# Maxima of the wide attention: one product into four rows, spread by four ScalarE instructions

**Trace summary.** One profiled execution on the slowest core, in us unless ns is written; L12 is line 12 of the kernel. 1 busy time (PEld: TensorE's weight loads), 2 busy tenths in 40 slices (PEclk: granted clock), 3 DMA queues, 4 the chain that ended last, 5 costly groups with the idle time before them and its releaser, 6 DMA issues.

```text
span 205.3 us, 4352 instructions; the slowest of 8 cores (202.1 to 205.3 us)
## 1 busy us (share of the span) xinstructions
PE 180.2 (88%) x1695; PEld 121.1 (59%) x1695; DVE 141.8 (69%) x354; ACT 90.0 (44%) x183; POOL 85.3 (42%) x112
## 2 busy tenths in 40 slices
PE   5968588778899978999988779899999999999991
PEld 4467376354575456756966224345555668888991
DVE  7589734364977867887568764889888676726163
ACT  3028457233360174764442577866685710010000
POOL 8976322759922002000025049787778760000002
PEclk9999969889999999999999669999999999999997
DMA  5899995000000000000000000000000000000000
GB/s 87 244 207 291 353 347 187 0 0 5 0 3 3 0 0 5 0 0 3 3 3 0 0 0 3 0 0 2 5 0 0 3 0 0 3 0 0 0 3 26
DMA packets 2038, 9.17 MB, mean 45 GB/s; under 512 B 353, under 2 KB 866, under 8 KB 1762
## 3 DMA queue, kind: packets, MB, share of 16 engines
q1 hardware_dynamic: 2018, 8.89, 15.0%
HBM read 8.76 MB, written 0.13 MB: 43 GB/s over the span
## 4 chain that ended last, share of the span: by engine, by line
PE 70%; DVE 14%; ACT 8%; issue 3%; DMA 1%; POOL 1%; SPq 0%; POOLq 0%; DVEq 0%; ACTq 0%
PE PS L1015 7%; PE PS L899 6%; PE PS L889 4%; PE PS L505 4%; PE PS L465 3%; PE PS L420 3%; PE PS L890 3%; PE PS L609 3%; PE PS L1032 3%; PE PS L915 2%; DVE NMP L1559 2%; PE PS L514 2%; PE PS L871 2%; PE PS L436 2%; DVE NMW L1972 2%
## 5 line engine op out<-in xcount | busy, mean ns | idle before, releaser
L1340 POOL TENSOR_TENSOR SM<-SM,powm 128x1 f32<-128x1 f32 (+2 forms) x12 | 7.3, 611 | 54.2 <-DVE SM L1500 54.2
L1972 DVE TENSOR_REDUCE NMW<-PS 128x1 f16<-128x512 f32 x32 | 20.7, 686 | 7.0 <-PE PS L871 6.5
L1060 ACT ACTIVATE AREA<-PS,LN_LIFT 128x512 f32<-128x512 f32 (+1 forms) x24 | 14.6, 632 | 20.8 <-PE PS L469 13.6
L1279 ACT ACTIVATE AREA<-PS,LN_LIFT 128x512 f32<-128x512 f32 x32 | 20.4, 685 | 7.3 <-PE PS L890 4.3
L1467 POOL TENSOR_TENSOR VP<-VP,AREA 128x512 f32<-128x512 f32 x16 | 20.3, 1270 | 6.6 <-ACT AREA L1279 5.9
L420 PE MATMUL PS<-identb 128*128 128x128 bf16 x207 | 15.5, 231 | 2.7 <-POOL identb L1325 2.1
L1559 DVE TENSOR_REDUCE NMP<-PS 128x4 f16<-128x512 f32 (+2 forms) x24 | 14.3, 625 | 4.8 <-PE PS L437 4.7
L420 PEld LDWEIGHTS PS<-identb 128*128 128x128 bf16 x207 | 14.0, 105 | 4.0 <-POOL identb L1325 2.1
L899 PE MATMUL PS<-AREA,VX 128*64 128x256 f32 x128 | 15.5, 385 | 0.0
L1985 DVE RECIPROCAL V<-PS 128x256 f32<-128x256 f32 x8 | 14.1, 1758 | 1.1 <-PE PS L908 0.8
L889 PE MATMUL PS<-AREA,KHL 128*128 128x512 f16 x32 | 13.3, 416 | 1.6 <-ACT AREA L1272 1.5
(11 more groups left out here) (318 smaller groups left out, 424.2 us busy)
## 6 DMA issues: line engine op xcount, KB each, us to landing
W<-in_w SPq DMA_DIRECT2D x1, 3460.0 KB, 28.8
W<-in_w SPq DMA_DIRECT2D x1, 1888.0 KB, 19.8
AREA<-in_convrows SPq DMA_DIRECT2D x1, 768.0 KB, 12.6
AREA<-in_w SPq DMA_DIRECT2D x1, 512.0 KB, 7.2
R<-in_rows SPq DMA_DIRECT2D x1, 512.0 KB, 9.7
W<-in_w SPq DMA_DIRECT2D x1, 416.0 KB, 13.8
W<-in_w SPq DMA_DIRECT2D x1, 259.0 KB, 6.2
W<-in_w SPq DMA_DIRECT2D x1, 256.0 KB, 4.9
```

The source lines that it names most:

```text
L1060: f(PN[:, n % RING, 0:HG * nq], bank(4 + n % 2, 0, HG * nq), func, scale=scale, bias=bias).then_inc(*did("p"))
L1279: f(PX[:, c % 2, kt, :], bank(3 + (NK * c + kt) % 2), ACT.Exp, scale=float(XD) ** -0.5, bias=LN_LIFT[:]).then_inc(*did("px"))
L1972: v.tensor_reduce(NMW[:, c, m:m + 1], bank(1 + n % 2 if n else 3), AX.X, ALU.max, negate=True).then_inc(*did("xmax"))
```

**Timings so far.**

- time, median of 3 runs: 205.91 us (205.76 to 207.12)
- time of the profiled execution: 207.01 us
- its span, slowest core: 205.3 us
- spans of the eight cores: 202.1 to 205.3 us
- mean granted TensorE clock, slowest core: 0.962
- TensorE busy: 180.2 us (88%)
- VectorE busy: 141.8 us (69%)
- ScalarE busy: 90.0 us (44%)
- GpSimd busy: 85.3 us (42%)
- TensorE's share of the chain that ended last: 70%

**Computes.**

```python
def _L1_xattn_ref(x, context, ...):
    # DIM_HEAD = 64, HEADS = 16, x: (8, 256, 128), context: (8, 512, 128)
    xn = layer_norm(x, ln_g, ln_b)
    cn = layer_norm(context, cln_g, cln_b)
    q = (xn @ Wq).reshape(b, n, HEADS, DIM_HEAD).transpose(0, 2, 1, 3) * scale
    kv = cn @ Wkv
    k, v = (kv[..., :DIM_HEAD], kv[..., DIM_HEAD:])
    sim = jnp.einsum('bhid,bjd->bhij', q, k)
    attn = jax.nn.softmax(sim, axis=-1)
    out = jnp.einsum('bhij,bjd->bhid', attn, v)
    out = out.transpose(0, 2, 1, 3).reshape(b, n, INNER) @ Wo
    ...
```

**Modification.** One product of the four columns of maxima with the identity gives four rows of 128 in partitions 0 to 3. ScalarE writes each block of 128 columns of `QX` in partitions 0 to 3, scaled for each partition by a column of the identity, so that only row m is kept in block m; four rows of ones in `KHX` then add the four rows up. The product also moves ahead of the sums of the chunk before.

```diff
             def wide_row(c):

                 pe.wait_ge(sig["xmax"], 4 * c + 4)
-                for m in range(4):
-                    ins = mm(PS[0:1, 6, m * P:m * P + P], NMW[:, c, m:m + 1], ident16[:], start=True, stop=True)
-                ins.then_inc(sig["row_ps"], 1)
+                mm(PS[0:4, 6, 0:P], NMW[:, c, :], ident16[:], start=True, stop=True).then_inc(sig["row_ps"], 1)
...
                 if c:
                     wide_weigh(c - 1)
+                if c + 1 < NP:
+                    wide_row(c + 1)
                 if c:
                     wide_sums(c - 1)
-                if c + 1 < NP:
-                    wide_row(c + 1)
                 if c >= 2:
                     wide_out(c - 2)
...
             def wide_row(c):
                 act.wait_ge(sig["row_ps"], c + 1)
-                f(QX[0:1, c, :], PS[0:1, 6, :], ACT.Copy).then_inc(*did("row"))
+                for m in range(4):
+                    f(QX[0:4, c, m * P:m * P + P], PS[0:4, 6, 0:P], ACT.Identity, scale=ident[0:4, m:m + 1]).then_inc(
+                        *did("row" if m == 3 else None))
...
-            g_.memset(KHX[0:1, :], 1.0).then_inc(*did("wide_set"))
+            g_.memset(KHX[0:4, :], 1.0).then_inc(*did("wide_set"))
```

**Estimate beforehand.** Two loops, TensorE without gaps and VectorE waiting for its second maxima pair, were taken to set the 6.21 us chunk. Losses of 0.6 (steady), 1.0 (start) and 0.2 us (last) made +1.8, taken as +1.6: 207.5 us, range 205.7 to 209.6.

**Effect.** Change in run time: +0.92%.

The changed kernel takes 208.66 us (median; 207.73 to 209.81), the kernel before, measured beside it, 206.51 us. The ratio is 1.0092 with a 95% interval of 1.0050 to 1.0134: slower by 0.9%, some 1.9 us.

The account below looks back on a forecast made before the run.

Parts of the forecast that it names:

- a sum of +1.6 us: Whole kernel: losses of 0.6, 1.0 and about 0.2 us make +1.8, less some that VectorE's loop can swallow in chunk 2.
- TensorE's work alone buys nothing in a steady chunk: Steady chunks of 6.21 us: shorter TensorE work alone, three of four products removed, can buy almost nothing.
- VectorE's single wait of 0.57 us: Steady chunk: VectorE waits only for its second pair of maxima, 0.57 us, about that pair's latency once the banks are free.
- The four blocks: ScalarE's four blocks of 128 columns: 0.31 us each overlapped, 1.25 for four, 0.65 more than one row of 512.
- The steady chunk: Five or six steady chunks: scores start near 154.3 instead of 154.19, about 0.1 us lost each, 0.6 us in all.
- a pure gain that starts ScalarE sooner: Transposition of the maxima moved ahead of the sums: it starts about 0.2 us sooner.
- VectorE's loop with its wait for the maxima: One of two loops said to set the 6.21 us rhythm; VectorE waits only for its second pair of maxima, 0.57 us.
- The start of the stage: First two chunks, where nothing hides the added ScalarE time: 0.35 + 0.65 = 1.0 us lost.
- the term of chunk 1: Chunk 1's copy, in the chain and starting when ScalarE comes free at 122.62: 0.65 us lost.
- The last chunk: Last chunk, which has no maxima to wait for: about 0.2 us lost.
- The other side: Blocks pipeline at 0.22 us, TensorE sets the rhythm, eight chunks regain 0.23 us each: 204.1 us; faster by over 1%: 0.05.

**Why the prediction was right in the outcome and wrong in one step.**

The prediction was a small loss: 207.5 us in a range of 205.7 to 209.6, from a sum of +1.6 us. Measured were 208.66 us against 206.51, ratio 1.0092 (1.0050 to 1.0134), about +1.9 us.

**The main cause.** ScalarE writes four blocks of 128 columns in 1.11 us where it made one copy of 512 in 0.59 us, and at the start of the stage, in chunks 0 and 1, nothing hides it. 1.5 of the stage's 2.0 us lie there. With the four blocks replaced by one copy of 4x512 (which leaves out the selection of the rows), all else as in the changed kernel, the time was 206.67 us, ratio 1.0014 (0.9985 to 1.0043) in place of 1.0092. The rest nearly cancels: one product for four, with that same copy and the old order, gave 0.9949 (0.9911 to 0.9987), and the move ahead of the sums takes that up to 1.0014, a loss of 0.65%; in the kernel before the move alone cost as much, 1.0064 (1.0032 to 1.0097).

**TensorE's work alone buys nothing in a steady chunk: right.** The prediction read from VectorE's single wait of 0.57 us that taking work off a TensorE without gaps wouldn't shorten the 6.21 us of a chunk. With only the three products taken away the chunk took 6.20 us. Its gain of 0.5% came from the ends of the stage, where the products lie in the chain.

**The four blocks: right in kind, a little too dear.** The estimate was 0.31 us for each, 1.25 for four; measured were 0.343 each (median), overlapped to 1.11 for four. The Trainium skill, "ScalarE: Activation LUTs", section "What ACT_TABLE_LOAD costs", gives an instruction 186 ns and 0.833 ns a column, 93 ns more for a per-partition operand, and an overlap of 93 ns between neighbours. By that page four blocks are an estimate of 3 x 293 + 386 ns = 1.26 us; the trace has 1.11 us, and it is the trace that counts.

**The steady chunk: the step that failed.** The prediction charged 0.1 us a chunk to ScalarE, 0.6 us in all, and took the move of the product ahead of the sums for a pure gain that starts ScalarE sooner. The chunk did lengthen, from 6.21 to 6.37 us, but by the move. With one copy in place of the four blocks it stayed at 6.37 us; with the move alone, on unchanged work, it was 6.53; with the reciprocal cut to half of its columns it fell to 6.16. The loop is: pair of maxima products 0.39, weighing 1.88, product that turns the maxima 0.15, sums 0.37, reciprocal 1.77, multiplication 0.42, maxima 1.21, and 0.18 of waits between them, 6.37 in all. From the start of the pair to the end of the sums it was 2.50 us before and 2.77 after: 0.15 for the product, the rest because the sums take 0.37 behind it where they took 0.23 right behind the weighing. Before, the sums could have ended 0.12 us later without harm to the reciprocal; the 0.15 us beyond that slack is the lengthening of the chunk. The prediction listed VectorE's loop with its wait for the maxima, but didn't ask what VectorE's reciprocal waits for and how late that may come. The four blocks would have cost about as much if the product had stayed behind the sums: 6.34 us, with ScalarE in the chain. So the move does hide ScalarE, as forecast; it pays 0.16 us for it on another engine. That the 0.6 us forecast for the steady chunks is near the 0.5 us measured is luck: the sum had the right size for a wrong reason.

**The start of the stage: right in place, and its size made by two things.** Counted were 1.0 us, 0.35 for chunk 0 and 0.65 for chunk 1; measured were 1.5 from the first product to the scores of chunk 2. At the full clock the four blocks cost 0.36 us up to the scores of chunk 0 and 0.36 from there to chunk 1: 7.35 us in all, with the four blocks and the old order, against 6.63 in the kernel before, on the one core of each whose clock didn't fall. So the term of chunk 1 was too large by itself. The rest came with TensorE's clock, which the prediction put at nothing. Where it fell to 1.2 GHz within 0.35 us of the first product, it was back after 3.1 to 3.7 us on all 17 cores of kernels without the four blocks and after 6.6 to 7.0 us on all 7 with them, and the same way took 8.96 to 9.01 us in the changed kernel against 7.65 to 7.66 before: 1.3 us for the 0.72 at the full clock. In such a stretch (112.5 to 116.0 us) TensorE was busy for 3.36 us in the kernel before and for 2.84 in the changed one. The Trainium skill, "TensorE: Matmul & The Clock Gate", section "What's actually happening", says that the hardware sets this clock by how busy TensorE has lately been; the trace agrees in direction, as the clock came back behind the 3.36 us and not behind the 2.84. That the clock stays low longer with the four blocks is shown; that the idle time of TensorE is what holds it down is argued, as no run held the clock fixed. The clock also goes with the result of the halved reciprocal, which shortened chunks 2 to 7 by 0.9 us and left the time at 208.36 us: every core of its trace had a mean clock of 0.79 or 0.86 from 110 to 134 us, and the first two chunks took 0.8 us more.

**The last chunk.** 0.2 us were counted; the distance from chunk 6 to chunk 7 went from 6.18 to 6.32 us, with one copy it was 5.95, and with the four blocks and the product behind the sums 6.54. There are no maxima to wait for there, so the row of maxima and ScalarE lie open in the chain.

**The other side.** The strongest case for a faster kernel was that TensorE sets the rhythm, at 204.1 us. Nothing was gained by taking away three of TensorE's products in the steady chunks (6.20 us), and the four blocks followed each other by 0.26 us, not 0.22, so it was far off.

**What to carry to other kernels.**

When an instruction is moved ahead of another in an engine's fixed order, ask who waits for the one that is pushed back and how much slack it has: here one short product ahead of the sums delayed their end by 0.27 us where 0.12 us were free, and lengthened every steady chunk by 0.16 us through VectorE's reciprocal, while TensorE itself had work taken off. An engine without gaps isn't thereby the limit; the idle time of the other engines, and what ends it, tells which loop is closed. And the first and last rounds of a pipeline must be priced apart, since work that is hidden in the middle stands open there: 1.5 of the 2.0 us of this change's loss lay in the first two rounds of eight.

**What was not expected of the hardware.**

A longer wait of TensorE at a stage's start went with a lower clock for longer, and that nearly doubled its cost: 0.72 us at the full clock, 1.3 us on cores whose clock fell at that moment, where it came back after 6.6 to 7.0 us and not after 3.1 to 3.7. The cores of one execution of the changed kernel took 20.5 to 22.9 us from the first product to the scores of chunk 3, with mean clocks from 0.93 to 0.79. And a copy of 4x512 from one block read four times costs ScalarE what a row of 1x512 does, 587 ns, while four blocks of 4x128 cost 1.11 us.
